# Last stage of a graph network: routing, weight loads and the loop over tokens in one program

### What is the reference?

```python
def _L1_ffn_ref(x, Wr, br, W1, b1, W2, b2, gamma, beta):   # x: 1 x 6250 x 256
    logits = jnp.mean(x, axis=1) @ Wr + br
    routing_weights = jax.nn.softmax(logits, axis=-1)
    ...  # scale: capacity / expected load where the load is above capacity (977)
    routing_weights = jax.nn.softmax(routing_weights * scale, axis=-1)
    top_w, top_i = jax.lax.top_k(rw_tok, 2)
    top_w = jax.nn.softmax(top_w, axis=-1)
    h = jax.nn.gelu(jnp.einsum('nd,edf->enf', xf, W1) + b1[:, None, :], approximate=False)
    y = jnp.einsum('enf,efd->end', h, W2) + b2[:, None, :]
    ...  # w_dense holds top_w at top_i
    out = jnp.einsum('ne,end->nd', w_dense, y).reshape(B, S, D)
    return _layer_norm(out + x, gamma, beta)

x = x + _L1_ffn_ref(_layernorm(x, axis=-1)[None], ...)[0]
```

### What was edited?

- The constants of the last stage (gamma, beta, Wr, br) are allocated before `nodes1` and loaded there, behind its first three loads.
- The two blocks of `ffn1` become one. Routing, weight loads and splits stand on each engine ahead of its loop; the first two groups' y3 and x3 are loaded before the routing is known, and the first group's input split precedes the routing chain on VectorE.
- W1 and b1 of both experts are loaded first, then W2 and b2, with a semaphore for each weight matrix. Each expert's weights are split by themselves: ScalarE rounds, VectorE subtracts. GpSimd has no part left in it.
- W2 is no longer scaled by the share. The activations are instead, as they are split: ScalarE's copy becomes an activation with a scale per partition, VectorE's subtraction a `scalar_tensor_tensor`.
- The product that makes the bias row stands on TensorE behind `up` of the first group. The routing's small results have PSUM banks 6 and 7 of their own.

The routing chain itself is moved word for word; its middle is left out here, and so are the removed lines of the first block, which stand in the kernel above.

```diff
@@ -201,6 +201,10 @@
             k.stage(edges, 1)
         with k.phase():
             k.ysum = k.sb("ysum", [P, D])
+            k.gamma = k.sb("f1gamma", [TB, 1, D])
+            k.beta = k.sb("f1beta", [TB, 1, D])
+            k.wr = k.sb("f1wr", [P, KD, E])
+            k.br = k.sb("f1br", [1, E])
             k.stage(nodes1)
             with k.phase():
                 k.stage(ffn1)
@@ -1688,6 +1692,9 @@
 
                 for g in range(3):
                     load(g)
+                for dst, src in [(k.gamma[:, 0, :], k.a["L1_ffn_gamma"].to_broadcast([TB, D])), (k.beta[:, 0, :], k.a["L1_ffn_beta"].to_broadcast([TB, D])),
+                                 (k.wr[:, :, :], k.a["L1_ffn_Wr"].rearrange("(h p) e -> p h e", p=P)), (k.br[:, :], k.a["L1_ffn_br"])]:
+                    sp.dma_start(dst, src).then_inc(S("small"), 16)
                 for g in range(NGRP):
                     sp.wait_ge(S("sum"), first_block[g + 1])
                     sp.dma_start(rows_of_group(k.x3, g), tile_of_group(xb[:, g % 3], g)).then_inc(S(f"kept{g % 3}"), 16)
@@ -2203,15 +2211,11 @@
     K = 2
     w1 = k.sb("f1w1", [P, K, KD, HID])
     w2 = k.sb("f1w2", [P, K, KH, D])
-    w2s = w2
     b1 = k.sb("f1b1", [P, K, KH])
     b2 = k.sb("f1b2", [1, K, D])
     b2m = k.sb("f1b2m", [1, K, D])
     bias = k.sb("f1bias", [TB, 1, D])
-    gamma = k.sb("f1gamma", [TB, 1, D])
-    beta = k.sb("f1beta", [TB, 1, D])
-    wr = k.sb("f1wr", [P, KD, E])
-    br = k.sb("f1br", [1, E])
+    gamma, beta, wr, br = k.gamma, k.beta, k.wr, k.br
     ones = k.sb("f1ones", [1, P])
     mean = k.sb("f1mean", [P, KD])
     row = k.sb("f1row", [1, 8, E])
@@ -2234,121 +2238,32 @@
     ps = k.ps
     psH = [[ps[:, 2 * q + c // 2, (c % 2) * 256:(c % 2) * 256 + GTOK] for c in range(KH)] for q in range(2)]
     psY = [ps[0:TB, 4 + q, 0:2 * D].rearrange("p (t d) -> p t d", t=2) for q in range(2)]
+    psM, psL, psP, psB = ps[:, 6, 0:KD], ps[0:1, 6, 64:64 + E], ps[:, 6, 128:128 + K], ps[0:TB, 7, 0:D]
     with nc.Block() as block:
         @block.sync
         def _(sp):
-            for dst, src in [(gamma[:, 0, :], a["L1_ffn_gamma"].to_broadcast([TB, D])), (beta[:, 0, :], a["L1_ffn_beta"].to_broadcast([TB, D])),
-                             (wr[:, :, :], a["L1_ffn_Wr"].rearrange("(h p) e -> p h e", p=P)), (br[:, :], a["L1_ffn_br"])]:
-                sp.dma_start(dst, src).then_inc(S("small"), 16)
+            group = lambda ap, g: ap[bass.ds(g * GTOK, GTOK), :].rearrange("(t p) d -> p t d", p=TB)
+
+            def load(g, q):
+                sp.dma_start(yg[:, q, :, :], group(k.y3, g)).then_inc(S(f"in{q}"), 16)
+                sp.dma_start(xg[:, q, :, :], group(k.x3, g)).then_inc(S(f"in{q}"), 16)
+
+            def store(g, q):
+                sp.wait_ge(S("out"), g + 1)
+                sp.dma_start(group(a["out"], g), res[:, q, :, :]).then_inc(S(f"stored{q}"), 16)
+
+            for q in range(2):
+                load(q, q)
             sp.wait_ge(S("besti"), 1)
             _, which = nc.values_load_multi_w_load_instructions(
                 besti[0:1, 0:K].bitcast(I32), engines=[ENGINE.SP], min_val=0, max_val=E - 1,
                 skip_runtime_bounds_check_because="a place in a row of eight")
             for j in range(K):
-                sp.dma_start(w1[:, j, :, :], a["L1_ffn_W1"][bass.ds(which[j], 1), :, :].rearrange("o (h p) n -> p (o h) n", p=P)).then_inc(S("w"), 16)
-                sp.dma_start(w2[:, j, :, :], a["L1_ffn_W2"][bass.ds(which[j], 1), :, :].rearrange("o (c p) n -> p (o c) n", p=P)).then_inc(S("w"), 16)
-                sp.dma_start(b1[:, j, :], a["L1_ffn_b1"][bass.ds(which[j], 1), :, :].rearrange("o p c -> p (o c)")).then_inc(S("w"), 16)
-                sp.dma_start(b2[:, j, :], a["L1_ffn_b2"][bass.ds(which[j], 1), :]).then_inc(S("w"), 16)
...
+                sp.dma_start(w1[:, j, :, :], a["L1_ffn_W1"][bass.ds(which[j], 1), :, :].rearrange("o (h p) n -> p (o h) n", p=P)).then_inc(S(f"w1_{j}"), 16)
+                sp.dma_start(b1[:, j, :], a["L1_ffn_b1"][bass.ds(which[j], 1), :, :].rearrange("o p c -> p (o c)")).then_inc(S("b1"), 16)
             for j in range(K):
+                sp.dma_start(w2[:, j, :, :], a["L1_ffn_W2"][bass.ds(which[j], 1), :, :].rearrange("o (c p) n -> p (o c) n", p=P)).then_inc(S(f"w2_{j}"), 16)
+                sp.dma_start(b2[:, j, :], a["L1_ffn_b2"][bass.ds(which[j], 1), :]).then_inc(S("b2"), 16)
             with sp.Fori(0, NG // 2 - 1) as i:
                 for q in range(2):
                     store(i * 2 + q, q)
@@ -2364,10 +2279,20 @@
         def _(pe):
             pe.sem_inc(S("down"), 2)
             pe.sem_inc(S("up"), 2 * K)
+            for h in range(KD):
+                last = nc.tensor.matmul(psM[:, h:h + 1], k.ysum[:, h * P:(h + 1) * P], k.ones[:, :], start=True, stop=True)
+            last.then_inc(S("mean_ps"), 1)
+            pe.wait_ge(S("mean"), 1)
+            for h in range(KD):
+                last = nc.tensor.matmul(psL, mean[:, h:h + 1], wr[:, h, :], start=(h == 0), stop=(h == KD - 1))
+            last.then_inc(S("logit_ps"), 1)
+            pe.wait_ge(S("pair"), 1)
+            nc.tensor.matmul(psP, ones[:, :], pair[:, 0:K], start=True, stop=True).then_inc(S("pcol_ps"), 1)
 
             def up(g, q):
                 pe.wait_ge(S("xp"), g + 1)
                 for j in range(K):
+                    pe.wait_ge(S("w1p"), j + 1)
                     pe.wait_ge(S("gelu"), g * K + (j + 1))
                     for c in range(KH):
                         for h in range(KD):
@@ -2377,6 +2302,7 @@
                     last.then_inc(S("up"), 1)
 
             def down(g, q):
+                pe.wait_ge(S("w2p"), K)
                 pe.wait_ge(S("hp"), g * K + K)
                 pe.wait_ge(S("read"), g + 1)
                 for tt in range(2):
@@ -2388,6 +2314,10 @@
                 last.then_inc(S("down"), 1)
 
             up(0, 0)
+            pe.wait_ge(S("b2m"), 1)
+            for j in range(K):
+                last = nc.tensor.matmul(psB, ones[:, 0:TB], b2m[:, j, :], start=(j == 0), stop=(j == K - 1))
+            last.then_inc(S("bias_ps"), 1)
             with pe.Fori(0, NG // 2) as i:
                 for q in range(2):
                     up(i * 2 + (1 + q), 1 - q)
@@ -2397,6 +2327,21 @@
         @block.scalar
         def _(act):
             act.sem_inc(S("gelu"), 2)
+            act.wait_ge(S("mean_ps"), 1)
+            nc.scalar.mul(mean[:, :], psM, 1.0 / N).then_inc(S("mean"), 1)
+            for n in range(2):
+                act.wait_ge(S("shifted"), n + 1)
+                nc.scalar.activation(row[:, 2, :], row[:, 1, :], ACT.Exp).then_inc(S("ex"), 1)
+            act.wait_ge(S("gap"), 1)
+            nc.scalar.activation(pair[:, 3:4], pair[:, 2:3], ACT.Exp).then_inc(S("ex"), 1)
+            for j in range(K):
+                act.wait_ge(S(f"w1_{j}"), 16)
+                nc.scalar.copy(w1p[:, 0, j, :, :], w1[:, j, :, :]).then_inc(S("w1_high"), 1)
+            for j in range(K):
+                act.wait_ge(S(f"w2_{j}"), 16)
+                nc.scalar.copy(w2p[:, 0, j, :, :], w2[:, j, :, :]).then_inc(S("w2_high"), 1)
+            act.wait_ge(S("b1"), 16 * K)
+            act.wait_ge(S("pcol"), 1)
 
             def gelu(g, q):
                 act.wait_ge(S("down"), g + 1)
@@ -2407,7 +2352,7 @@
                     last.then_inc(S("gelu"), 1)
                     act.wait_ge(S("gelu"), g * K + (j + 3))
                     act.sem_inc(S("pause"), 1)
-                    nc.scalar.copy(hp[:, q, 0, j, :, :], hT[:, q, j, :, :]).then_inc(S("h_high"), 1)
+                    nc.scalar.activation(hp[:, q, 0, j, :, :], hT[:, q, j, :, :], ACT.Copy, scale=pcol[:, j:j + 1]).then_inc(S("h_high"), 1)
 
             gelu(0, 0)
             with act.Fori(0, NG // 2) as i:
@@ -2425,6 +2370,7 @@
 
             def finish(g, i, q):
                 n = g + 1
+                dve.wait_ge(S("bias"), 1)
                 dve.wait_ge(S(f"in{q}"), i * 32 + 32)
                 nc.vector.tensor_tensor(yg[:, q, :, :], yg[:, q, :, :], both(bias), ALU.add).then_inc(S("biased"), 1)
                 nc.vector.tensor_tensor(xg[:, q, :, :], xg[:, q, :, :], both(beta), ALU.add).then_inc(S("shifted_x"), 1)
@@ -2453,11 +2399,60 @@
                 for j in range(K):
                     dve.wait_ge(S("h_high"), g * K + (j + 1))
                     dve.sem_inc(S("pause"), 1)
-                    nc.vector.tensor_tensor(hp[:, q, 1, j, :, :], hT[:, q, j, :, :], hp[:, q, 0, j, :, :], ALU.subtract).then_inc(S("hp"), 1)
+                    nc.vector.scalar_tensor_tensor(hp[:, q, 1, j, :, :], hT[:, q, j, :, :], pcol[:, j:j + 1], hp[:, q, 0, j, :, :],
+                                                   ALU.mult, ALU.subtract).then_inc(S("hp"), 1)
 
             split_x(0, 0)
+            done = [0]
+
+            def link(ins):
+                done[0] += 1
+                ins.then_inc(S("chain"), 1)
+                dve.wait_ge(S("chain"), done[0])
+
```

(60 more changed lines are left out.)

### What did one profiled run look like?

The page is one execution under the profiler, slowest core; times in us unless marked ns, Lnnn a source line. Parts: engine busy times, 40 slices in busy tenths (PEclk is TensorE's granted clock), DMA queues, the critical chain, the costliest instruction groups (busy, mean ns, idle before and its releaser), DMA issues. The chain is left out here.

```text
span 3542.4 us, 82319 instructions
## 1 busy us (share of the span) xinstructions
PE 3015.2 (85%) x22671; PEld 2267.9 (64%) x22671; DVE 2544.1 (72%) x8331; ACT 2297.3 (65%) x8890; POOL 2128.5 (60%) x2224
## 2 busy tenths in 40 slices
PE   7399999999999874999966499999898989864998
PEld 5266666666666553899954266666666666534998
DVE  6288787888787775344455488888888888784777
ACT  3277676777676632444423389989898888863665
POOL 3577777777777256566631677777777777262000
PEclk9599998999899855999988699999999999956999
DMA  7655555555555266322258555555555555242222
GB/s 182 135 142 136 133 142 135 135 143 134 136 141 129 57 210 177 103 78 78 78 164 230 134 145 144 148 139 141 141 146 140 139 140 139 66 156 79 68 68 66
DMA packets 534216, 460.40 MB, mean 130 GB/s; under 512 B 315117, under 2 KB 457059, under 8 KB 533790
## 3 DMA queue, kind: packets, MB, share of 16 engines
q0 software_dynamic: 90400, 250.88, 25.6%
q1 hardware_dynamic: 442429, 204.60, 23.1%
q10 hardware_dynamic: 960, 0.01, 0.0%
HBM read 378.47 MB, written 76.70 MB: 128 GB/s over the span
## 5 line engine op out<-in xcount | busy, mean ns | idle before, releaser
L902 POOL DMA_INDIRECT e1g<-rows,srcE x832 | 832.3, 1000 | 264.8 <-issue 251.6
L1169 DVE TENSOR_TENSOR acc<-acc,ps 128x384 f32 x1664 | 902.4, 542 | 117.1 <-PE ps L1194 78.5
L902 POOL DMA_INDIRECT e0g<-rows,srcE x832 | 810.2, 974 | 260.8 <-issue 249.9
L1181 ACT ACTIVATE e1msg<-e1g,e1wt 128x32 f32<-128x32 f32 x4160 | 904.0, 306 | 48.4 <-PE ps L1194 43.9
L1181 ACT ACTIVATE e0msg<-e0g,e0wd 128x64 f32<-128x64 f32 x2704 | 688.6, 334 | 79.4 <-PE ps L1194 64.5
L1193 PE MATMUL ps<-e1onehot,e1msg 128*128 128x128 f32 x3328 | 591.8, 302 | 70.9 <-DVE e1msg L1143 35.5
L1193 PE MATMUL ps<-e0onehot,e0msg 128*128 128x128 f32 x3328 | 632.0, 316 | 7.8 <-issue 2.1
L1193 PEld LDWEIGHTS ps<-e1onehot,e1msg 128*128 128x128 f32 x3328 | 452.0, 197 | 177.8 <-DVE acc L1169 102.6
L1193 PEld LDWEIGHTS ps<-e0onehot,e0msg 128*128 128x128 f32 x3328 | 470.9, 205 | 120.0 <-issue 67.2
L1194 PE MATMUL ps<-e0onehot,e0wt 128*4 128x128 f32 x1664 | 337.0, 286 | 0.0
L1194 PE MATMUL ps<-e1onehot,e1wt 128*8 128x128 f32 x1664 | 333.3, 283 | 0.0
(11 more groups left out here) (346 smaller groups left out, 4756.9 us busy)
## 6 DMA issues: line engine op xcount, KB each, us to landing
e0relrow<-rel_rows SPq DMA_DIRECT2D x52, 512.0 KB
e1relrow<-rel_rows SPq DMA_DIRECT2D x52, 512.0 KB
ex_xs<-xs SPq DMA_DIRECT2D x56, 257.0 KB, 2.8
e0g<-rows,srcE POOLq DMA_INDIRECT x832
e0edw<-edst SPq DMA_DIRECT2D x832, 3.0 KB
e1g<-rows,srcE POOLq DMA_INDIRECT x832
e1edw<-edst SPq DMA_DIRECT2D x832, 6.0 KB
t_ya<-yab SPq DMA_DIRECT2D x24, 512.0 KB, 6.9
```

The source lines that it names most:

```text
L902: nc.gpsimd.indirect_dma_start(g[:, u, j, :], None, k.rows, bass.IndirectOffsetOnAxis(ap=row, axis=0),).then_inc(S(f"gathered{u}"), 16)
L1169: nc.vector.tensor_tensor(window, window, aggr[j % NSLOT], ALU.add).then_inc(S("added"), 1)
L1181: last = nc.scalar.activation(msg[:, j % NSLOT, h * DH:(h + 1) * DH], g[:, u, j, h * DH:(h + 1) * DH], ACT.Copy, scale=weight(u, j)[:, h, :])
```

### How fast was the old version?

| what | value |
|---|---|
| median of 3 runs | 3535.67 us |
| profiled execution's own time | 3544.5 us |
| its span in the profile | 3542.4 us |
| mean granted TensorE clock | 0.888 |
| TensorE busy over the span | 3015.2 us (85%) |
| VectorE, ScalarE, GpSimd busy | 2544.1, 2297.3, 2128.5 us |
| one load of ScalarE's function table (the row of L2406) | 1283 ns, 25 times |
| first matmul of the last stage | at 3211.54 us |
| first `up` matmul of its loop | at 3246.58 us |

### What was predicted before the run?

TensorE was taken to bound the last stage's loop, and one serial path the stretch before it. A first product some 21 us earlier, less up to 2.06 us for the bias product, netted about 20 us: 3515.5 us, range 3510 to 3521.

### Did it help?

The edit hardly moved the run time (-0.34%).

The changed kernel takes 3521.21 us (median of 9 runs, 3515.31 to 3528.99) where the kernel before takes 3534.58 us on the same chip (9 runs, 3528.91 to 3537.51). The ratio is 0.9966, 95% interval 0.9957 to 0.9976: about 12 us faster (0.0034 x 3534.58). Some 20 us were forecast, so about two fifths of the gain are missing.

What follows compares the result with a forecast made beforehand.

Steps and rivals of the forecast that it cites:

- The start of the last stage: Before the last stage's loop: a shorter serial path starts the first product at 3225 to 3226, some 21 us earlier.
- The bias product between two groups: On TensorE in the last stage's loop: the bias product between two groups gives back up to 2.06 us.
- the share on the activations changes an operation on ScalarE and one on VectorE, both with slack: In the last stage's loop: scaling the activations adds no time, as ScalarE and VectorE are about three quarters busy.
- The strongest way to the other side: In the loop: scaled copy forces ScalarE table reloads beside Gelu, costing some 42 us, about 3557 us; given little chance.
- The price of 42 us: Loop cost over 25 groups if table reloads made ScalarE take 13.4 us a group against TensorE's 11.7.
- The rival of the experiments: In the loop: one program (waits, bias product, late ScalarE start) causes the loss, period near 11.59 us; no chance given.

### Why was the prediction wrong?

**The start of the last stage: right, about a microsecond short.** The sum had the first product of the loop some 21 us earlier; it came 20.06 us earlier (14.98 us into the stage instead of 35.04). Routing ended 3.0 us earlier, as summed (the first weight load issued 6.74 us into the stage instead of 9.74). The first W1 took 5.77 us from its issue to the cast that needs it, where 4 to 5 us were estimated. W2's split and the bias inputs were ready before TensorE needed them.

**The bias product between two groups: right.** Up to 2.06 us were to be given back there. It took 1.12 us on TensorE, and the second `up` began 9.05 us after the first instead of 7.85, 1.2 us later.

**The step that failed: "the share on the activations changes an operation on ScalarE and one on VectorE, both with slack".** The change scaled the activations by their expert's share in every group, where the kernel before scaled W2 once, and the sum put that at nothing. The slack was read off busy shares, three quarters, and a busy share is not slack where two engines wait for each other. ScalarE and VectorE form a ring: Gelu and rounding of both experts, VectorE's second subtraction, its additions and statistics, ScalarE's root in the layer norm, the load of Gelu's table, the next group's Gelu. In the loop of the kernel before ScalarE waits for VectorE's variance alone (3.06 us a group), VectorE for ScalarE alone, and the ring took 11.288 us a group. TensorE took 11.297 us (its `up` from 3265.85 to 3514.38 us, 22 rounds). The loop was balanced to a hundredth of a microsecond, and what lengthens the ring is paid for once a group: with the scaled forms alone put into the kernel before, operations 0.263 us longer made the round 0.265 us longer.

**The main cause of the missing gain.** The first product of the loop came 20.06 us earlier, but from there to the end the changed kernel took 304.90 us instead of 295.82: 9.08 us were given back, most of them to the scaled forms in the ring. ScalarE's rounding takes 1132 ns instead of 1030, twice a group, and VectorE's subtraction 1260 instead of 1201, 0.263 us together, 6.0 us in 23 rounds. The round went from 11.288 to 11.590 us, and 23 rounds from 259.62 to 266.58 us: 6.96 of the 9.08 us. The rest is 0.85 us before the first group's root, where the bias product lies, and 1.27 us behind the 24th, where TensorE, having waited 4.53 us, runs its last `down` in 7.94 instead of 5.84 us and VectorE waits 1.09 us for it. Three runs show the cause from three sides. The plain forms put back, and W2 scaled instead, brought the round to 11.327 us and the stretch from the first product to the end from 304.9 to 297.5 us. The scaled forms alone, with a scale of one, in the kernel before made it 11.553 us a round, the stretch 303.6 us, 7.8 longer, and the kernel about 6 us slower (ratio 1.0016, 1.0002 to 1.0029). And with the scaled forms kept but two of VectorE's additions, 1.2 us, moved out of the ring, the round was 11.298 us and the time 3510.97 us, a ratio of 0.9924 to the kernel before (0.9909 to 0.9939).

The Trainium skill, "ScalarE: Activation LUTs", section "What ACT_TABLE_LOAD costs", says that each operand with one value per partition adds about 93 ns to an activation; the 102 ns measured here agree. It would have given the prediction an estimate of ScalarE's part, but not the reason that it counts.

**Why early rows misled.** TensorE's 100% over 217 us said that it set the pace. It was also 100% busy from 3290 to 3350 us in the changed kernel, where the ring was already the slower one: TensorE worked off a lead. Its `up` and its `down` each came again after 11.26 to 11.33 us from 3240 to 3404.25 us, as in the kernel before; from the `down` at 3410.10 to the `up` at 3485.31 us it was 11.49 to 11.67 us, the ring's pace, and the lead ends in the 4.53 us wait in front of the last 48 products.

**The strongest way to the other side: did not happen.** It was that the scaled copy would make ScalarE reload its table beside Gelu. The loads are 25 and 24, as before, so none came with the 50 scaled copies. The Trainium skill, "ScalarE: Activation LUTs", section "Table sets: the hidden batching unit", says that cheap functions such as copy lie in every set; the trace agrees. The price of 42 us was worked out with 11.7 us for TensorE's group, a sum of records that overlap and of a slower first group; by the measured round of 11.30 us ScalarE's 8.2 us are 7.95 (152.79 of 217 us busy), and the price is some 44 us.

**The rival of the experiments,** that the one program itself costs the loss (more waits in the loop), holds for a small rest: the two kernels with one program and the old order of additions have rounds 0.04 us longer than their counterparts with two blocks (11.327 against 11.288 with plain forms, 11.590 against 11.553 with scaled). With the scaled forms, where the ring sets the pace, that is about 0.9 us in 23 rounds. With the plain forms it costs nothing: TensorE runs without a gap to its last product, and all of the 1.7 us by which that kernel's stretch is longer than before lie in the first group (second `up` 9.67 us after the first, 7.85 before). In both, ScalarE has a gap of 0.16 to 0.20 us before Gelu's table load in every other round, where the kernel before has 0.07 to 0.09, about 0.05 us a round; what makes it was not tried.

**What stays open.** The stages ahead of the last one vary between executions: `nodes1`, the stage ahead of it, began between 3081 and 3092 us in the five traces. So the timed differences carry more than the last stage. Against the kernel before, three agree with the last stage of the traces within their intervals: 12 us gained by the ratio and 10.98 in the traces for the change, 18 and 18.45 with the plain forms put back, about 6 and 8.0 lost with the scaled forms alone. With the additions moved it is some 27 us (21.6 to 32.2) by the ratio and 19.85 in the traces. The 7 us between these two are not explained by the last stage.

### What carries over to other kernels?

A loop in which TensorE is always busy can still be one step from being bound elsewhere: follow one group round the loop through every engine that hands it on, add up that ring, and compare it with TensorE's period, before adding a tenth of a microsecond to any operation in it. Idle time of an engine is slack only if nothing in the ring waits behind the operation; work that needs nothing from the ring belongs in its idle gaps. A scale that can be put on a weight once is cheaper there than on activations in every round, unless the ring has room.

### What was not expected of the hardware?

- The scaled forms are not free: 1132 against 1030 ns on ScalarE and 1260 against 1201 ns on VectorE for 128 x 1000 elements, whether the scale holds the shares or ones.
- After a wait of 4.53 us TensorE's granted clock was 0.50 (1.2 GHz) for the first 4 us of its last 48 products, and they took 7.94 instead of 5.84 us. With the scaled forms alone in the kernel before it was the same: a wait of 4.39 us, a clock of 0.50, and 8.06 us. The wait was paid for twice. Busy time by stretch of the changed kernel (PE, PEld, DVE, ACT, POOL, clock, DMA share, GB/s):

```profile
3496.80:3501.30 4.50, 0.00 (x0) 0.01 (x1) 2.59 (x3) 4.18 (x7) 0.00 (x0) 0.75 0.30 71
3501.30:3505.30 4.00, 3.97 (x19) 4.00 (x19) 3.31 (x10) 0.29 (x1) 0.00 (x0) 0.50 0.30 105
```
